# Feed-forward of a two-layer perceiver: the first expert layer as three fp16 products, with its weights split ahead, and other weights loaded in local attention

**Profile.** The page is one execution under the profiler, slowest core; times in us unless marked ns, Lnnn a source line. Parts: engine busy times, 40 slices in busy tenths (PEclk is TensorE's granted clock), DMA queues, the critical chain, the costliest instruction groups (busy, mean ns, idle before and its releaser), DMA issues.

```text
span 1753.2 us, 42808 instructions
## 1 busy us (share of the span) xinstructions
PE 1511.5 (86%) x16785; PEld 986.6 (56%) x16785; DVE 1147.7 (65%) x2577; ACT 1011.3 (58%) x2071; POOL 790.2 (45%) x746
## 2 busy tenths in 40 slices
PE   4898989989898855785899999999999999974998
PEld 2565656656666534773455555555555555553887
DVE  3788888888888844215677777777777777754000
ACT  1787888888787810221666666666666666641232
POOL 2677778877787810000344444444444444430000
PEclk9999999999999965898999999999999999995999
DMA  6677887887778640830989889989989989870576
GB/s 201 127 170 159 170 169 169 170 168 169 165 171 174 122 135 0 290 138 13 173 159 167 157 152 165 172 155 163 164 154 152 173 164 157 145 160 0 191 271 212
DMA packets 736225, 275.44 MB, mean 157 GB/s; under 512 B 667466, under 2 KB 725540, under 8 KB 735780
## 3 DMA queue, kind: packets, MB, share of 16 engines
q1 hardware_dynamic: 736036, 272.85, 72.8%
HBM read 92.83 MB, written 12.98 MB: 60 GB/s over the span
## 4 chain that ended last, share of the span: by engine, by line
PE 50%; DVE 16%; ACT 10%; DMA 10%; issue 10%; POOL 2%; SPq 1%; DVEq 0%; POOLq 0%; ACTq 0%
PE ps_ring L1341 12%; PE ps_o L1418 10%; DMA probsT<-expert_w 6%; PE ps_s L1381 5%; PE ps_s L1298 4%; DVE probsT L902 4%; DMA expert_w<-in_L_ffn_W_dram 3%; PE ps_s L1389 3%; PE ps_o L1528 3%; DVE vals L902 3%; ACT vals L751 2%; PE ps_ring L1292 2%; PE ps_o L1341 2%; ACT kT L778 2%; DVE O L970 2%
## 5 line engine op out<-in xcount | busy, mean ns | idle before, releaser
L1341 PE MATMUL ps_ring<-w,ctxT 128*128 128x512 f16 (+1 forms) x1848 | 363.7, 333 | 21.9 <-DVE kT L916 8.0
L929 DVE CUSTOM_DVE_ANT_0 masked_s<-ps_s,pad,neg 128x896 f32<-128x896 f32 x224 | 256.6, 1146 | 77.4 <-issue 55.0
L1341 PEld LDWEIGHTS ps_ring<-w,ctxT 128*128 128x128 f16 x1848 | 160.9, 98 | 177.4 <-issue 26.7
L686 POOL CAST expert_w<-probs 128x896 f16<-128x896 f32 x112 | 104.3, 932 | 336.8 <-ACT probs L778 336.8
L778 ACT ACTIVATE probs<-masked_s,neg 128x896 f32<-128x896 f32 x224 | 233.8, 1044 | 4.4 <-DVE neg L929 3.8
L751 ACT ACTIVATE vals<-ps_ring 128x256 f16<-128x256 f32 (+1 forms) x254 | 121.1, 477 | 196.6 <-PE ps_ring L1341 163.8
L688 POOL TENSOR_TENSOR expert_w<-probs,expert_w 128x896 f16<-128x896 f32 x112 | 212.0, 1893 | 9.0
L902 DVE SCALAR_TENSOR_TENSOR vals<-ps_ring,vals 128x256 f16<-128x256 f32 (+1 forms) x254 | 137.3, 541 | 93.7 <-ACT vals L751 92.8
L1418 PE MATMUL ps_o<-probsT,vals 128*32 128x128 f16 (+1 forms) x6328 | 161.1, 223 | 32.2 <-DMA probsT<-expert_w 23.2
L1418 PEld LDWEIGHTS ps_o<-probsT,vals 128*32 128x32 f16 (+1 forms) x6328 | 139.7, 105 | 65.2 <-issue 59.7
L902 DVE SCALAR_TENSOR_TENSOR probsT<-ps_ring,probsT 128x384 f16<-128x384 f32 (+1 forms) x224 | 135.6, 616 | 10.6 <-ACT probsT L751 9.9
(11 more groups left out here) (336 smaller groups left out, 2884.4 us busy)
## 6 DMA issues: line engine op xcount, KB each, us to landing
expert_w<-in_L_ffn_W_dram SPq DMA_DIRECT2D x32, 1024.0 KB, 7.0
third<-in_ctx_dram SPq DMA_DIRECT2D x14, 896.0 KB, 6.7
kept_ctxT<-ctxT SPq DMA_DIRECT2D x14, 896.0 KB, 8.5
expert_w<-in_L_ffn_W_in_dram SPq DMA_DIRECT2D x8, 1024.0 KB, 4.9
expert_w<-in_L_ffn_W_out_dram SPq DMA_DIRECT2D x8, 1024.0 KB, 7.1
ctxT<-kept_ctxT SPq DMA_DIRECT2D x14, 512.0 KB, 4.8
ctxT<-kept_ctxT SPq DMA_DIRECT2D x14, 384.0 KB, 4.3
probsT<-expert_w SPq DMA_TRANSPOSE x168, 3.6
```

Source lines behind the costliest of these rows:

```text
L686: pool.tensor_copy(hi, whole(L, h)).then_inc(L.lead, 1)
L929: dve.tensor_tensor_reduce(masked_s[:, n, :], ps_s[:, 1024 * n:1024 * n + BLK], added, 1.0 if L.masked else -1.0, neg[:, (m + 2) % 3, h:h ...
L1341: ins = pe.matmul(dst, ctxT[:, x, c, t * P:(t + 1) * P], w16[:, c, y, half * w:(half + 1) * w], start=i == 0, stop=i == len(passes) - 1 an ...
```

**Timings so far.**

| what | before |
|---|---|
| profiled execution | 1754.91 us, span 1753.2 us, mean granted clock 0.95 |
| busy share of the span | PE 86%, PEld 56%, DVE 65%, ACT 58%, POOL 45% |
| stretch 700 to 745 us (routing and first experts of layer one) | PE busy 35.05 us of 45, granted clock 0.83, DMA share 0.79 |
| stretch 1642 to 1750 us (most experts of layer two) | PE busy 101.00 us of 108, granted clock 1.00, ACT 32.02, DVE 6.78, DMA share 0.74 |
| activations of layer two's feed-forward (L833) | 128 of 128x128, 36.6 us busy, 368 ns each from start to end |
| stretch 640 to 700 us (local attention) | DMA share 0.04 |

**Computes.**

```python
x1   = layernorm(x)
comb = top2 routing weights of x1 @ W_gate            # 128 x E
y    = x + comb @ b_out
for e in range(E):                                    # 8, then 16
    h = func(x1 @ W_in[e] + b_in[e])                  # 256 -> 1024
    y = y + comb[:, e] * (h @ W_out[e])               # 1024 -> 256
```

**Patch.** The first-layer weights get semaphores of their own (`w1_in`), apart from the second layer's (`w2_in`). From expert 2 on, ScalarE rounds 16 times the weights to fp16 and VectorE forms the fp16 remainder, into pairs that lie in other tensors; x is split likewise; TensorE sums high x high, x high with weight remainder, x remainder with weight high, and ScalarE divides by 16 in the activation. Experts 0 and 1 stay in fp32. The first layer of expert 0 stands ahead of the wait for the routing. A first-layer slot is loaded again as soon as its pair is split. `x1big` and the first context tiles are loaded once the first cross attention's output is there, into places that local attention leaves alone, and `la1` behind the experts. The loops over rounds of experts are unrolled.

```diff
-        hT = vflat[:, 4096:4096 + 2 * HID]...
+        hT = q16[...].bitcast(FP32).rearrange("p (s t n) -> p s t n", s=2, t=HT)
+        w1_pairs = [w.bitcast(FP16).rearrange("p (c v n) -> p c v n", c=DC, v=2) for w in (third[:, 0:2048], wide_a)]
+        x_pair = xn[:, :].bitcast(FP16).rearrange("p (v c n) -> p v c n", v=2, c=DC)
...
# SyncE
+            def load_experts(w, E, base):
+                for e in range(E - 2):
+                    if e < 2:
+                        sp.wait_ge(hid_full, (base + e) * 2 + 2)
+                        load_w1(w, e + 2)
+                    if 1 <= e < E - 3:
+                        sp.wait_ge(w1_split, pairs_before(e + 1, base) + DC)
+                        load_w1(w, e + 3)
+                    sp.wait_ge(y_full, base + e + 1)
+                    load_w2(w, e + 2)
...
             after(sp, "x0.done")
-            for s in range(SLOTS):
-                expert_load(*w0, s, s)
-            after(sp, "la.out_ps")
+            for e in range(2):
+                load_w1(w0, e)
+                load_w2(w0, e)
+            after(sp, "x0.out")
+            load("x1big")
             sp.wait_ge(ctx_stored, NBLK * 16)
             for r in range(2):
                 ctxT_load(0, r)
-            load("x1big")
+            load_experts(w0, 8, 0)
             load("la1")
-            with sp.Fori(0, 8 // SLOTS - 1) as i:
-                for s in range(SLOTS):
-                    sp.wait_ge(y_full, i * SLOTS + (s + 1))
-                    expert_load(*w0, i * SLOTS + (SLOTS + s), s)
...
# ScalarE, behind the activations of expert e
+                    if e + 2 < E:
+                        split_high(e + 2, base)
+            def split_high(e, base):
+                act.wait_ge(w1_in[e % 2], (e // 2 + 1 + (4 if base else 0)) * 16)
+                for c in range(DC):
+                    act.activation(w1_pairs[e % 2][:, c, 0, :], win[:, e % 2, c, :], ACT.Copy,
+                                   scale=WSCALE).then_inc(w1_high, 1)
...
# VectorE, ahead of adding expert e
+                        for c in range(DC):
+                            dve.wait_ge(w1_high, pairs_before(e + 2, base) + c + 1)
+                            pair = w1_pairs[e % 2]
+                            dve.scalar_tensor_tensor(out=pair[:, c, 1, :], in0=win[:, e % 2, c, :], scalar=WSCALE,
+                                                     in1=pair[:, c, 0, :], op0=ALU.mult,
+                                                     op1=ALU.subtract).then_inc(w1_split, 1)
...
# TensorE
+            def hidden(tag, e, base):
+                n = base + e
+                if e >= 2:
+                    pe.wait_ge(w1_split, pairs_before(e, base) + DC)
+                else:
+                    pe.wait_ge(w1_in[e % 2], (1 + (4 if base else 0)) * 16)
+                if e == 2:
+                    after(pe, tag + ".x_pair")
+                passes = [(c, x, y) for c in range(DC) for x, y in ((0, 0), (0, 1), (1, 0))]
+                for half in range(2):
+                    if n >= 2:
+                        pe.wait_ge(hid_ready, n * 2 + half - 3)
+                    for t in range(4):
+                        ...
+                        if e < 2:
+                            ins = project(dst, lambda c: win[:, e % 2, c, cols], lambda c: xT[:, c, :])
+                            continue
+                        for i, (c, x, y) in enumerate(passes):
+                            ins = pe.matmul(dst, w1_pairs[e % 2][:, c, y, cols], x_pair[:, x, c, :],
+                                            start=i == 0, stop=i == len(passes) - 1)
+                    ins.then_inc(hid_full, 1)
             def experts(tag, E, base):
+                hidden(tag, 0, base)
                 after(pe, tag + ".comb")
```

More of the change, by code:

```diff
@@ L195, in perceiver @@
                   "bias": routed, "bias.sb": routed, "logits": routed, "top": routed, "exp": routed, "comb": routed,
-                  "combT": routed, "combT.sb": routed, "bias_ps": routed, "bias_used": routed,
+                  "x_high": routed, "x_pair": routed, "combT": routed, "combT.sb": routed, "bias_ps": routed, "bias_used": routed,
                   "turned": ["la", "x1"], "turned.sb": ["la", "x1"], "pv": attentions, "scores": attentions,
@@ L293, in perceiver @@
         v_self = vflat[:, 6144:7168]
-        wm1 = wide_a.rearrange("p (c n) -> p c n", c=DC)
         qT = q16[:, :, :, :].rearrange("p h t q -> p (h t q)").bitcast(FP32)[:, 0:1024].rearrange("p (t q) -> p t q", t=8)
-        hT = vflat[:, 4096:4096 + 2 * HID].rearrange("p (s t n) -> p s t n", s=2, t=HT)
-        attn = kflat[:, 4224:4224 + D]
+        hT = q16[:, :, :, :].rearrange("p h t q -> p (h t q)").bitcast(FP32).rearrange("p (s t n) -> p s t n", s=2, t=HT)
+        attn = kflat[:, 6144:6144 + D]
+        w1_pairs = [w.bitcast(FP16).rearrange("p (c v n) -> p c v n", c=DC, v=2) for w in (third[:, 0:2048], wide_a)]
+        x_pair = xn[:, :].bitcast(FP16).rearrange("p (v c n) -> p v c n", v=2, c=DC)
         kflat16 = probsT[:, :, :, :].rearrange("p a b c -> p (a b c)")
@@ L378, in perceiver @@
         mask_ready = sem("mask_ready")
-        expert_in = [sem(f"expert_in{s}") for s in range(SLOTS)]
+        w1_in = [sem(f"w1_in{s}") for s in range(SLOTS)]
+        w2_in = [sem(f"w2_in{s}") for s in range(SLOTS)]
+        w1_high = sem("w1_high")
+        w1_split = sem("w1_split")
         hid_full = sem("hid_full")
@@ L423, in perceiver @@
             "x1big": [(kflat[:, 4096:6144].rearrange("p (c n) -> p c n", c=DC), chunked(a["L1_xattn_Wq"])),
-                      (vflat[:, 0:4096].rearrange("p (c n) -> p c n", c=DC), chunked(a["L1_xattn_Wkv"])),
-                      (wm1, chunked(a["L1_xattn_Wm"]))],
+                      (vflat[:, 2048:6144].rearrange("p (c n) -> p c n", c=DC), chunked(a["L1_xattn_Wkv"])),
+                      (O[:, :], a["L1_xattn_Wm"][0:P, :]), (factors[:, :], a["L1_xattn_Wm"][P:D, :])],
             "la1": [(la_wq[:, :, :], chunked(a["L1_attn_Wq"])), (la_wk[:, :, :], chunked(a["L1_attn_Wk"])),
@@ L441, in after, with pairs_before @@
             eng.wait_ge(stage(name), place(name)[1])
[L443 to L447, removed]
+        def pairs_before(e, base):
+            return (e - 2 + (6 if base else 0)) * DC
         def all_blocks(body):
@@ L484, in mask_load, with load_w1, load_w2 @@
                 sp.dma_start(masks[m], mask_blocks[b]).then_inc(mask_in, 16)
-            def expert_load(w1, w2, e, slot):
-                sp.dma_start(win[:, slot, :, :], w1[e].rearrange("(c p) n -> p c n", p=P)).then_inc(expert_in[slot], 16)
-                sp.dma_start(wout[:, slot, :, :], w2[e].rearrange("(t p) n -> p t n", p=P)).then_inc(expert_in[slot], 16)
+            def load_w1(w, e):
+                sp.dma_start(win[:, e % 2, :, :], w[0][e].rearrange("(c p) n -> p c n", p=P)).then_inc(w1_in[e % 2], 16)
+            def load_w2(w, e):
+                sp.dma_start(wout[:, e % 2, :, :], w[1][e].rearrange("(t p) n -> p t n", p=P)).then_inc(w2_in[e % 2], 16)
+            def load_experts(w, E, base):
[8 more added lines that the diff above has]
+                    load_w2(w, e + 2)
             def transpose_keys(L, half, slot, tiles, place):
@@ L610, in _ @@
             sp.wait_ge(L1.scores, NBLK * HEADS)
-            expert_load(*w1, 0, 0)
+            load_w1(w1, 0)
+            load_w2(w1, 0)
+            load_w1(w1, 1)
             sp.wait_ge(L1.sent_in[0], L1.used_at(NBLK - 1, 8) * 16)
[L613 to L617, removed]
+            load_w2(w1, 1)
+            load_experts(w1, 16, 8)
             after(sp, "f1.done")
@@ L822, in softmax_exps @@
                 act.activation(src, src, ACT.Exp).then_inc(stage(tag + ".exps"), 1)
-            def experts(E, func, bias_cols, base):
[L826 to L838, removed]
+            def split_high(e, base):
[3 more added lines that the diff above has]
+                                   scale=WSCALE).then_inc(w1_high, 1)
+            def experts(E, func, bias_cols, base):
+                for e in range(E):
+                    n = base + e
+                    for half in range(2):
+                        act.wait_ge(hid_full, n * 2 + (half + 1))
+                        bank = (n % 2) * 2 + half
+                        for t in range(4):
+                            m = half * 4 + t
+                            ins = act.activation(
+                                hT[:, n % 2, m, :], ps_s[:, bank * 512 + t * P:bank * 512 + (t + 1) * P], func,
+                                bias=bias_cols[:, e * HT + m:e * HT + m + 1], scale=1.0 / WSCALE if e >= 2 else 1.0)
+                        ins.then_inc(hid_ready, 1)
+                    if e + 2 < E:
+                        split_high(e + 2, base)
             ln_root("x0")
@@ L1061, in experts @@
                 after(dve, tag + ".bias_used")
+                dve.tensor_copy(x_pair[:, 0, :, :], xT[:, :, :]).then_inc(stage(tag + ".x_high"), 1)
```

(49 more changed lines are left out.)

**Effect.** The kernel now needs 1.6% less time.

The changed kernel took a median of 1727.2 us (1726.59 to 1732.29, 4 runs) against 1758.21 us before (4 runs on the same chip): ratio 0.984, 95% interval 0.982 to 0.986. The forecast was 1722 us with a range of 1715 to 1734.

The account below looks back on a forecast made before the run. The prediction took a ring of two expert slots, reloaded only when free, to bound both feed-forwards. Gains of 24 us (experts), 8 (early first layers) and 3 (first two experts) made 35 us: 1722 us expected, range 1715 to 1734.

Parts of the forecast that it names:

- The ring of two slots: Both feed-forwards: two expert slots, each reloaded only when free, bind the kernel at 7.60 us an expert; the change breaks this.
- The 7.14 us load: Feed-forwards: the weight load that could start only when its slot was free, taking 7.14 us to land.
- The sum 20 x (7.6 - 6.4): Both feed-forwards: 6 and 14 experts take the fp16 pairs, each falling from 7.6 to 6.4 us; 24 us gained.
- The new price of an expert: Expert with pairs: 48 matmuls at 59 ns, about 2.84 us, plus second layer 3.47; 6.3, say 6.4 us with ScalarE waits.
- The 3.83 us that the prediction read for a first layer: Feed-forwards before the change: TensorE's time for one expert's first layer, beside 3.47 us for a second.
- the splits stay hidden: Feed-forwards: the splits on ScalarE and VectorE lie beside the second layer and should add no time.
- the way to be slower which the prediction named: ScalarE's in-order queue: a late weight load holds the next expert's activations behind its split; 9.4 us an expert, about 1785 us; slower 0.04.
- The early first layer: Start of each feed-forward: beginning the first layer ahead of the routing hides most of its slow first pass; about 4 us each, 8 in all.
- the first two experts: Start of each feed-forward: these experts, still fp32, no longer wait at the following load; some 3 us gained over both.
- 35 - 7: 35 is the forecast total gain in us: 24 from the experts, 8 from the early first layers, 3 from the first two experts.
- "Cost nothing": Other weights loaded during local attention: they meet idle DMA queues and cost nothing.

**Why the prediction was right, and where its steps failed.**

**The main cause.** Three things make up the 31 us. An expert had lasted 7.60 us: 7.03 us of TensorE's matmuls, and 0.57 us more because its slot's weights came late. Loads that start as soon as their slot is free took off the wait, fp16 products brought the matmuls to 6.35 us, and the first layer of expert 0 moved under the routing. By the traces the two feed-forwards went from 203.6 to 172.3 us, 31.3 us less, where the medians give 1758.21 to 1727.2. They are taken apart here by a kernel that differs from the changed one in that every first layer stays in fp32 and nothing is split (180.1 us for both feed-forwards; slots loaded early, the first layer of expert 0 ahead of the routing, and the second cross attention's loads moved):

| part | us | from |
|---|---|---|
| first layer of expert 0 ahead of the routing | 10.3 | routing's matmul to expert 0's second layer: 13.1 to 7.9 us and 13.7 to 8.6 us |
| slots loaded as soon as they are free, with the moved loads and unrolled loops | 13.7 | the rest of both stretches, 176.8 us before, 163.2 with early loads and fp32 |
| three fp16 products, split two ahead | 7.3 | 163.2 to 155.8 us |
| together | 31.3 | |

The products bring 20 x 0.68 = 13.6 us to the steady pace, but the waits that the splits cause at the two starts take about 6.1 back (1.8, and 2.6 + 1.7; see below), which leaves 7.5 of which the traces show 7.3.

**The ring of two slots set the pace, as the prediction said, but by far less than it seemed.** The 7.14 us load stands on the chain of waits, yet it ran beside the other slot's expert: TensorE waited 7.1 us for loads in 108 us. With the slots loaded early, and everything in fp32, an expert took 7.03 us: 0.57 us of the 1.25 are the wait, 0.68 the products. Products with late loads gained at most 0.1 us an expert in either order of ScalarE's work that was tried (7.5 and 13.8 us), though in both that order is part of the price. The sum 20 x (7.6 - 6.4) came out because the change has both cures.

**The new price of an expert was right, term by term not quite.** The forecast was 2.84 us for the products and 3.47 for the second layer, rounded up to 6.4 us an expert; measured are 6.35. The 48 products take 2.68 us, 56 ns each, where 59 ns were read off a stretch of transposes. They replace 3.57 us of fp32 (16 matmuls of 223 ns, four times 56): a ratio of 0.75. The 3.83 us that the prediction read for a first layer belong to one that starts behind a wait. The Trainium skill, FP8 and Floating Point Precision, TensorE Precision Notes, gives a true fp32 matmul four passes through the array; three products instead of four passes is that ratio, and this trace agrees (0.75). The Trainium skill, TensorE: Matmul & The Clock Gate, Back-to-back issue gap, gives about 81 ns to each pair of weight load and 128-column matmul in a sustained stream; 48 of these would make an estimated 3.9 us, more than fp32, and the 56 ns measured here do not bear that out. The second layer rose from 3.46 to 3.67 us behind fp16 products, which the sum did not hold; that the two misses, 0.16 us below and 0.20 above, cancel is luck.

**That the splits stay hidden was right, and it hangs on their order.** ScalarE's two passes (2.0 us) and VectorE's two (2.4 us) for expert e + 2 run beside the second layer of expert e and the first of e + 1. With ScalarE splitting only one expert ahead, behind the activations, they stand in a loop (first layer 2.87, activations 1.14, split 0.95 and 2.37 us) of 7.50 us an expert, and the kernel took 1742.37 us in place of 1727.2. Splitting two ahead needs the early loads in turn: with both matrices loaded only when an expert is done, the activations stood behind a split that waited for its weights, an expert took 13.8 us and the kernel 1865.94 us in its one run. That was the way to be slower which the prediction named, at 9.4 us and 1785 us; its mechanism was right and its price too low: landing (4.8 us), split (2.0), activations (1.0) and second layer (5.7) came one after the other in every expert, and 2.1 us of the last go with TensorE's lower clock (0.75 in the mean of that stretch).

**The early first layer was undersized.** 4 us each were forecast for beginning it ahead of the routing, 5.2 and 5.1 measured. The wait for the routing that it now fills is 3.9 and 4.2 us. The rest goes mostly with TensorE's clock, which has risen by the end of the first layer (granted 0.50 at the routing's transpose and the bias matmul before, 1.00 at both after): on the chain of waits they take 0.12 and 0.69 us where they took 0.39 and 1.22, and in the first feed-forward the first layer itself 5.13 in place of 5.71. With the first layer of expert 0 put back behind the routing, 8.3 us of the stretches came back.

**The step that failed is the start of each feed-forward.** The prediction gave the first two experts 3 us of gain over both feed-forwards and put no price on the splits there. Taking 10.3 us for the head and 20 x 1.25 us from the 31.3 us leaves a cost of 4.0 us instead. The split of expert 3 waits for its weights in ScalarE's queue ahead of the activations of expert 2, so TensorE stands still ahead of that expert's second layer, 1.8 us in the first feed-forward and 2.6 us in the second, where the layer then also takes 5.38 us in place of 3.69. That is 6.1 us of cost; against the 4.0 it leaves some 2.1 of gain, not far from the 3 forecast. It is the wait that the prediction named as its strongest way to be slower, once in each feed-forward and not in every expert. Forecast and measurement meet as 35 - 7 (3 of gain turned into 4 of cost) + 2.3 (head) + 1 (20 x 0.05) = 31.3 us: the miss at the starts is partly covered by the head, which was forecast too low.

**"Cost nothing" was too little for the other weights.** The prediction gave the move of the second cross attention's weights into local attention no term. With them loaded behind local attention again, expert 2's weights took 11.15 us to land and the first feed-forward 65.1 us in place of 59.2 (both feed-forwards 176.6 in place of 172.3). It is no gain over the kernel before, whose loads for expert 2 were asked for only at 720.4 us; it keeps the earlier request from queueing behind those weights.

**What stays open.** Why the second layer takes 0.2 us more behind fp16 products is open. The starts of single matmuls in the trace show where: the first pass of the second layer starts 0.20 us after the last product where the products start 0.06 us apart, and its second pass 0.29 us after that, where the others are 0.22 us apart. The shares of loads and products (13.7 and 7.3 us) hold for that order of adding them, and for the stretches: by the medians the kernel with early loads and fp32 throughout is 14.3 us slower than the changed one (1741.49 and 1727.2 us), where the stretches give 7.8; the rest lies outside the feed-forwards, and its cause is open. The unrolled loops were not run alone; before the change TensorE's waits between the experts all ended with a load.

**What to carry to other kernels.**

A transfer that stands on the chain of waits is a limit only for as long as its consumer really stood still: hold it against the idle time ahead of the waiting engine (in the second feed-forward 7.1 us in all, though each load took 7.1 us) and against that engine's own work in one period before pricing its removal. Freed, these loads gave 13.7 us where TensorE had stood still 10.6 in both feed-forwards; the other 3.1, some 0.3 for each of the eleven waits, fit the overlap of neighbouring matmuls that a wait breaks. When a conversion is put on an engine that also has the critical activations, its place in that engine's order and the arrival of its input are one decision: two ahead with early loads gave 6.35 us, one ahead 7.50, two ahead with late loads 13.8. And an expert or a tile that needs nothing from a serial stretch belongs in front of it, also because the small matmuls of that stretch then run at the higher clock.

**What the runs showed of the hardware.**

- A wait of TensorE cost more than its length where the clock fell after it. After 2.6 us of standing still in the changed kernel (second feed-forward) and 5.4 us with the other weights loaded behind local attention (first feed-forward) the 16 passes of the next second layer took 5.38 and 5.70 us, at granted clocks of 0.69 and 0.65; after 1.8 us (changed kernel, first feed-forward), 1.95 us (other weights behind local attention, second) and two waits of 1.0 and 0.9 us (first layer behind the routing, second) they took 3.69 us at 1.00.
- Behind 3 MB that had been asked for 7 to 8 us before and had not landed, a load of 1 MB took 11.15 us to land, against some 5 us on an idle queue (asked for at 711.47, its split begun at 716.35; DMA share 0.00 from 700 to 712 us), so the early request came no earlier than what was asked for before it let it.
- The DMA engines did not run out: the changed kernel moved 279 GB/s at a busy share of 0.80 from 1638 to 1721 us, and TensorE was busy for 82.97 of those 83 us:

```profile
1638.00:1721.00 83.00, 82.97 (x834) 74.37 (x832) 31.28 (x35) 50.44 (x126) 0.00 (x0) 1.00 0.80 279
```

(stretch, its length, busy us of PE, PEld, DVE, ACT and POOL, granted clock, DMA share, GB/s; kernel after.)
